# The first feed-forward norm moved, chunk by chunk, into the selective scan

## The diff under test

The norm block goes. The scan's block makes the norm of chunk c inside chunk c + 1, one step at a state: mean (state 6), centring and square (7), variance (8), Ln and Exp (9), the product with 1/std (10), modulation (11), row transposes and their copy (12), logits and their copy (14). The residual add moves from state 6 to state 5. Mean, variance, rows and logits share the output projection's PSUM bank. The last chunk's steps follow in series behind the scan. Rows are stored by the scan block, which waits for the stores; logits come to routing in SBUF. The weight load and its memset move into the block of routing and experts. Both functions of the norm come from one ScalarE table loaded ahead. The selection table is made for 16 rows of states in place of 32.

```diff
-        sel = sb("sel", [96, 32, P], BF16)
+        sel = sb("sel", [96, NS, P], BF16)
...
+        class ChunkNorm:
...
+            def mean(self, pe, c):
+                pe.matmul(bank(self.mean_bank(c)), mean_w[:], x[:, c * CH:(c + 1) * CH],
+                          start=True, stop=True).then_inc(self.mean_ready, 1)
+            def centre(self, dve, c):
+                dve.wait_ge(self.mean_ready, c + 1)
+                if c >= self.ring:
+                    dve.wait_ge(self.h_ready, c - self.ring + 1)
+                dve.tensor_tensor(self.xc[:, c % self.ring, :], x[:, c * CH:(c + 1) * CH], bank(self.mean_bank(c)),
+                                  ALU.subtract).then_inc(self.centred, 1)
+            def square(self, act, c):
+                act.wait_ge(self.centred, c + 1)
+                if c >= self.ring:
+                    act.wait_ge(self.normed, c - self.ring + 1)
+                act.activation(self.sq[:, c % self.ring, :], self.xc[:, c % self.ring, :],
+                               ACT.Square).then_inc(self.squared, 1)
+            def variance(self, pe, c):
+                pe.wait_ge(self.squared, c + 1)
+                pe.matmul(bank(self.var_bank(c)), mean_w[:], self.sq[:, c % self.ring, :],
+                          start=True, stop=True).then_inc(self.var_ready, 1)
+            def root(self, act, c):
+                s = self.sq[:, c % self.ring, :]
+                act.wait_ge(self.var_ready, c + 1)
+                act.activation(s, bank(self.var_bank(c)), ACT.Ln, bias=ln_eps[:]).then_inc(self.log_ready, 1)
+                act.wait_ge(self.log_ready, c + 1)
+                act.activation(s, s, ACT.Exp, scale=-0.5).then_inc(self.rstd_ready, 1)
+            def norm(self, dve, c):
+                k = c % self.ring
+                dve.wait_ge(self.rstd_ready, c + 1)
+                dve.tensor_tensor(self.xc[:, k, :], self.xc[:, k, :], self.sq[:, k, :],
+                                  ALU.mult).then_inc(self.normed, 1)
+            def modulate(self, act, c):
+                act.wait_ge(self.normed, c + 1)
+                act.activation(h[:, c * CH:(c + 1) * CH], self.xc[:, c % self.ring, :], ACT.Identity,
+                               bias=self.shift, scale=self.scale).then_inc(self.h_ready, 1)
+        class RowsOut:
...
+            def turn(self, pe, c):
+                pe.wait_ge(self.norm.h_ready, c + 1)
+                for t in range(TPC):
+                    mm = pe.transpose(bank(self.rows_bank(c))[:, t * P:(t + 1) * P],
+                                      h[:, c * CH + t * P:c * CH + (t + 1) * P], ident[:])
+                mm.then_inc(self.rows_psum, 1)
+            def logits(self, pe, c):
+                pe.wait_ge(self.norm.h_ready, c + 1)
+                for t in range(TPC):
+                    mm = pe.matmul(bank(self.logit_bank(c))[:, t * NE:(t + 1) * NE],
+                                   h[:, c * CH + t * P:c * CH + (t + 1) * P], wg[:, self.layer, :],
+                                   start=True, stop=True, skip_group_check=True)
+                mm.then_inc(self.logit_psum, 1)
+            def take_rows(self, act, c):
+                act.wait_ge(self.rows_psum, c + 1)
+                if c >= self.ring:
+                    act.wait_ge(self.rows_stored[c - self.ring], 16)
+                act.activation(self.rows[:, c % self.ring].rearrange("p t d -> p (t d)"), bank(self.rows_bank(c)),
+                               ACT.Copy).then_inc(self.rows_ready, 1)
+            def take_logits(self, act, c):
+                act.wait_ge(self.logit_psum, c + 1)
+                act.activation(lg[:, c * TPC:(c + 1) * TPC, :].rearrange("p t e -> p (t e)"),
+                               bank(self.logit_bank(c))[:, 0:TPC * NE], ACT.Copy).then_inc(self.logit_ready, 1)
+            def store(self, sp, c):
+                sp.wait_ge(self.rows_ready, c + 1)
+                sp.dma_start(self.dram[c * CH:(c + 1) * CH].rearrange("(t p) d -> p t d", p=P),
+                             self.rows[:, c % self.ring]).then_inc(self.rows_stored[c], 16)
...
+                    if before:
+                        before["sp"](sp)
...
+                    if before:
+                        before["pool"](pool)
                     pool.memset(cum[:, 0:1], 0.0).then_inc(padded, 1)
                     pool.memset(hid[:], 0.0).then_inc(padded, 1)
                     pool.wait_ge(src_ready, 1)
-                    pool.wait_ge(rows_stored, 16 * NC)
+                    if given:
+                        for done in given.rows_stored:
+                            pool.wait_ge(done, 16)
+                    else:
+                        pool.wait_ge(rows_stored, 16 * NC)
...
-                    psl = PS[:, 0:NT * NE].rearrange("p (t e) -> p t e", e=NE)
+                    if given:
+                        dve.wait_ge(given.logit_ready, NC)
+                    psl = lg[:] if given else PS[:, 0:NT * NE].rearrange("p (t e) -> p t e", e=NE)
                     if with_bias:
                         step(dve.tensor_tensor(lg[:], psl, rb[:].unsqueeze(1).broadcast_to([P, NT, NE]), ALU.add))
-                    else:
+                    elif not given:
                         step(dve.tensor_copy(lg[:], psl))
                     left = lg
...
-                YG_AT, PROJECT_AT, X_AT, BIAS_AT = 1, 4, 6, 4
+                YG_AT, PROJECT_AT, X_AT, BIAS_AT = 1, 4, 5, 4
+                MEAN_AT, CENTRE_AT, VAR_AT, ROOT_AT, NORM_AT, OUT_AT, TURN_AT, LOGIT_AT = 6, 7, 8, 9, 10, 11, 12, 14
...
+                norm = ChunkNorm("f0", 0, 3, 4, ctx, lambda c: O_BANK, lambda c: O_BANK, ring=1)
+                rows0 = RowsOut("f0", 0, ctx, norm, lambda c: O_BANK if c < NC - 1 else Y_BANK, lambda c: O_BANK, ring=1)
...
+                            if n == NS - 1 and c > 0:
+                                rows0.store(sp, c - 1)
+                    rows0.store(sp, NC - 1)
+                    for done in rows0.rows_stored:
+                        sp.wait_ge(done, 16)
...
-                        pe.wait_ge(x_added, c + 1)
+                        if c > 0:
+                            pe.wait_ge(rows0.logit_ready, c)
...
+                    def norm_step(c, n):
+                        if n == MEAN_AT:
+                            pe.wait_ge(x_added, c + 2)
+                            norm.mean(pe, c)
+                        elif n == VAR_AT:
+                            norm.variance(pe, c)
+                        elif n == TURN_AT:
+                            rows0.turn(pe, c)
+                        elif n == LOGIT_AT:
+                            pe.wait_ge(rows0.rows_ready, c + 1)
+                            rows0.logits(pe, c)
                     def chunk(c, follows):
                         for n in range(NS):
                             if n in DVE_N:
                                 spread(c, n)
+                            if follows:
+                                norm_step(c - 1, n)
                             if n >= LAG:
                                 add_y(c, n - LAG)
...
                     project(NC - 1)
+                    for n in range(NS):
+                        norm_step(NC - 1, n)
...
+                    act.preload_act_table_set("natural_log_exp_and_others")
+                    def norm_step(c, n):
+                        if n == CENTRE_AT:
+                            norm.square(act, c)
+                        elif n == ROOT_AT:
+                            norm.root(act, c)
+                        elif n == OUT_AT:
+                            norm.modulate(act, c)
+                        elif n == TURN_AT:
+                            rows0.take_rows(act, c)
+                        elif n == LOGIT_AT:
+                            rows0.take_logits(act, c)
...
+                            if c > 0:
+                                norm_step(c - 1, n)
+                    for n in range(NS):
+                        norm_step(NC - 1, n)
...
+                            if n == CENTRE_AT and follows:
+                                norm.centre(dve, c - 1)
+                            if n == NORM_AT and follows:
+                                norm.norm(dve, c - 1)
...
                     add_x(NC - 1)
+                    norm.centre(dve, NC - 1)
+                    norm.norm(dve, NC - 1)
+            return rows0
...
-        layernorm("f0", 0, 3, 4, beside=dict(sp=load_weights, pool=zero_tail,
-                                             pe_end=lambda pe, h_ready: logits(pe, h_ready, 0)))
...
-        moe("f0", 0, H0, 1e-20, False, 5, *weights0, s_w0, 16 * len(loads0), loads=attention_loads)
+        moe("f0", 0, H0, 1e-20, False, 5, *weights0, s_w0, 16 * len(loads0), loads=attention_loads, given=rows0,
+            before=dict(sp=load_weights, pool=zero_tail))
```

(63 more changed lines are left out.)

## The program it belongs to

```python
h = _layernorm(x) * (1 + ca) + sa
x = x + ga * attn(h)          # attn: u, delta, B, C from h, then
    # h_t = exp(delta*A) * h_(t-1) + delta*B*u ; y = sum_n h*C   (16 states n, 256 channels)
    # y * silu(res) @ W_out + b_out
h = _layernorm(x) * (1 + cb) + sb
x = x + gb * moe(h)
    # logits = h @ Wg.T ; scores = softmax(logits) ; w, idx = top_k(scores, 2) ; w /= w.sum()
    # out = sum over the two experts of w * (silu(h@W1.T) * (h@W3.T)) @ W2.T
```

## Baseline

| what | value |
|---|---|
| time, median of 3 runs | 856.81 us |
| profiled execution: its time, its span | 852.95 us, 850.5 us |
| VectorE, GpSimd, TensorE, ScalarE busy, whole span | 533.3, 474.2, 568.5, 341.3 us |
| scan block | from about 75 to 302 us |
| norm block, with logits | 302.3 to 320.9 us |
| routing, first instruction of VectorE to first gather | 321.96 to 341.33 us |
| first transpose of gathered rows on TensorE | 365.63 us |
| in the norm, one of: mean or variance product (8 matmuls, 4 chunks) | 3.67 us for four chunks |
| Ln, Exp, modulation, each of 128x512 | 0.68, 0.62, 0.80 us |
| 16 transposes of rows, copy of 512 rows, store | 3.65, 0.60, 2.5 us |
| GpSimd memset of the w2 tail, of the hidden tile | 2.65, 0.74 us |

### Profiler output for the unedited kernel

The page is one execution under the profiler, slowest core; times in us unless marked ns, Lnnn a source line. Parts: engine busy times, 40 slices in busy tenths (PEclk is TensorE's granted clock), DMA queues, the critical chain, the costliest instruction groups (busy, mean ns, idle before and its releaser), DMA issues. The chain is left out here.

```text
span 850.5 us, 8634 instructions
## 1 busy us (share of the span) xinstructions
PE 568.5 (67%) x2142; PEld 341.2 (40%) x2142; DVE 533.3 (63%) x875; ACT 341.3 (40%) x575; POOL 474.2 (56%) x371
## 2 busy tenths in 40 slices
PE   6770577766677864079999359996747651577772
PEld 3320122222222243057677237884234240466661
DVE  3666999999999737024344346998959362233333
ACT  5765543443434262023333264665213620122332
POOL 2154898998979910227676125774347002277771
PEclk9895789999999985579999688997978955699995
DMA  3000656443353166001111404000000010011115
GB/s 114 4 9 8 136 105 113 109 108 93 97 117 106 50 203 198 19 16 54 46 52 47 112 1 149 0 0 1 0 0 0 1 50 19 9 53 54 50 51 158
DMA packets 43974, 53.39 MB, mean 63 GB/s; under 512 B 6304, under 2 KB 28896, under 8 KB 43552
## 3 DMA queue, kind: packets, MB, share of 16 engines
q1 hardware_dynamic: 38944, 42.70, 19.1%
q0 software_dynamic: 4992, 10.23, 4.1%
HBM read 44.39 MB, written 8.52 MB: 62 GB/s over the span
## 5 line engine op out<-in xcount | busy, mean ns | idle before, releaser
L967 PE MATMUL PS<-prod,ident 128*128 128x512 f32 x256 | 135.0, 658 | 37.4 <-POOL prod L1032 33.0
L1032 POOL TENSOR_TENSOR prod<-st,cs 128x1024 f32<-128x1024 f32 x64 | 149.0, 2354 | 17.4 <-DVE st L1071 17.4
L1071 DVE TENSOR_TENSOR_SCAN st<-PS,st,db 128x512 f32<-128x512 f32 x128 | 155.5, 1265 | 0.0
L1003 ACT ACTIVATE PS<-delta,a_neg 128x512 f32<-128x512 f32 x128 | 88.1, 691 | 113.9 <-DVE st L1071 113.8
L433 POOL DMA_INDIRECT y_rows_f<-ob_f,dest_f x78 | 76.9, 986 | 81.3 <-DVE ob_f L547 62.7
L425 POOL DMA_INDIRECT xb_f<-h_rows_f,src_f x78 | 75.5, 968 | 61.9 <-DVE src_f L520 38.8
L336 PE MATMUL PS<-expert_w,xt_f 128*128 x312 | 102.4, 452 | 0.0
L394 ACT ACTIVATE sg_f<-PS 128x352 f32<-128x352 f32 (+1 forms) x78 | 33.1, 424 | 153.2 <-PE PS L336 153.2
L967 PEld LDWEIGHTS PS<-prod,ident 128*128 128x128 f32 x256 | 50.3, 206 | 98.4 <-POOL prod L1032 51.1
L542 DVE TENSOR_TENSOR hid_f<-sg_f,PS 128x352 f32<-128x352 f32 (+1 forms) x78 | 36.8, 472 | 71.3 <-PE PS L336 51.7
L329 PE MATMUL PS<-ident,xb_f 128*128 128x128 f32 x78 | 25.4, 325 | 77.0 <-issue 51.9
(11 more groups left out here) (254 smaller groups left out, 1054.8 us busy)
## 6 DMA issues: line engine op xcount, KB each, us to landing
cs<-bc_rows SPq DMA_DIRECT2D x64, 256.0 KB, 3.5
bb<-bc_rows SPq DMA_DIRECT2D x20, 256.0 KB, 4.4
yb_f<-y_rows_f SPq DMA_DIRECT2D x16, 256.0 KB, 4.9
expert_w<-in_w SPq DMA_DIRECT2D x2, 1408.0 KB, 7.8
expert_w<-in_w SPq DMA_DIRECT2D x4, 512.0 KB, 10.1
h_rows_f<-rows_f SPq DMA_DIRECT2D x8, 256.0 KB, 2.5
expert_w<-in_w SPq DMA_DIRECT2D x2, 1024.0 KB, 6.6
xb_f<-h_rows_f,src_f POOLq DMA_INDIRECT x78, 2.5
```

The source lines that it names most:

```text
L967: mm = pe.matmul(bank(Y_BANK + j), ident[:], prod[:, n % RP, j, :], start=(n == 0), stop=(n == NS - 1))
L1003: act.activation(bank(DA_BANK + (n % RA) * HV + j), delta[:, j, c * CH:(c + 1) * CH], ACT.Exp, scale=a_neg[:, j, n:n + 1]).then_inc(da_rea ...
L1032: pool.tensor_tensor(prod[:, n % RP], st[:, n], cs[:, n % RC, :].unsqueeze(1).broadcast_to([P, HV, CH]), ALU.mult).then_inc(prod_ready, 1)
L1071: dve.tensor_tensor_scan(st[:, n, j, :], bank(DA_BANK + (n % RA) * HV + j), db[:, n % RB, j, :], initial=st[:, n, j, CH - 1:CH], op0=ALU.m ...
```

## On the chip

New time over old: 1.0304, so slower.

The changed kernel takes 880.83 us (median of 4 runs, 878.68 to 885.70) against 855.35 us for the kernel before, measured beside it: a ratio of 1.0304, 95% interval 1.0246 to 1.0362. It is slower, as forecast, by more than twice the forecast amount and above its range (859 to 874). The profiled execution took 880.68 us, with a span of 878.9 us.

A forecast was written before the change was run, and what follows sets the result against it. VectorE was taken to bound the scan; added work and waits of 1.4 + 4.25 = 5.6 us a chunk, 17 us in three, less 5 us saved, gave +12, shaded to +11: 868 us, range 859 to 874.

The forecast's parts named there:

- the two waits for spreads: In chunks 1 to 3, VectorE's input terms of states 7 and 10 wait about 2.1 and perhaps 0.7 us.
- VectorE as the engine that sets the pace: In the scan, VectorE is busy 53.99 of 55 us a chunk, so work or waits added there lengthen the stage.
- Its own added work: In chunks 1 to 3, the change puts 2 x 0.69 us of VectorE work into each.
- The wait of state 8's scan for its exponential: After centring, ScalarE's square (0.63 us) stands ahead of state 8's exponential (0.69): about 1.45 us of wait a chunk.
- The wait of state 7's input term for its spread: TensorE's mean, awaiting the residual add, and a y sum precede the spread: about 2.1 us of wait a chunk.
- The wait of state 10's input term: On TensorE, the variance and two y sums stand ahead of state 10's spread: perhaps 0.7 us a chunk.
- The saving at the end of the stage: From the last residual add to routing's first reduction, about 15.2 us in place of 20.3, saving 5 us.
- The later weight load: Should cost nothing, as TensorE's first transpose of gathered rows, 24 us after the first gather, waits for neither weights nor rows.

## Afterwards

### Why the direction was right and the size wrong

The main cause, shown by the runs: TensorE takes the norm's mean and variance at places in its program where their inputs are not ready, and the spread that VectorE needs next (the product that lays one state's B out over the partitions, for VectorE's input term) is queued behind them. VectorE, the engine that sets the pace, waited 22.9 us for spreads in the three chunks that carry a norm. With TensorE's mean and variance moved two states later, and nothing else changed, these waits were 2.3 us and the kernel took 860.42 us, 7.6 above the kernel before beside it, where the changed kernel was 25.5 above. TensorE's wait for the residual add alone, put with that add's earlier place into the kernel before, without any norm work in the scan, made it 863.60 us against 852.81. The clock lengthened the waits: TensorE, having stood idle, began each time at its lower clock, and with idle products keeping it busy up to the waits they were 12.3 us.

The step of the prediction that failed is the price of the two waits for spreads: 2.1 and 0.7 us a chunk, 8.4 us in three chunks. The first was worked out with TensorE's times at the full clock, the second only put at "perhaps 0.7 us". They measured 22.9 us. The steps one by one:

- VectorE as the engine that sets the pace: right. Its own added work, two operations of 0.66 and 0.70 us in each of three chunks, was forecast at 4.1 us and measured 4.1.
- The wait of state 8's scan for its exponential, behind ScalarE's square: forecast 1.45 us a chunk, measured 1.37 to 1.38. It was not simply to be had back: with the square moved behind the exponentials, on top of TensorE's move, these waits were gone and the time was 861.32 us against 860.42.
- The wait of state 7's input term for its spread, behind the mean and a y sum (the products that add up one state's results): the mechanism was right, the size failed. It was priced at 2.1 us, with 1.1 us for the mean and 1.7 for the y sum. Measured were 4.60, 4.82 and 4.04 us, because TensorE had stood idle for 6.62 us before, and the mean and the y sum then ran at a granted clock near 0.5, the level of 1.2 GHz. A float32 product of 512 columns then took 0.85 us in place of 0.43: in chunk 1 the mean took 2.08 us and the y sum 3.61, where 1.12 and 1.88 are their times at the full clock.
- The wait of state 10's input term, behind the variance and two y sums: forecast 0.7 us, measured 3.52, 2.15 and 3.24 us, for the same reason. TensorE had waited 5.1 to 5.3 us for the square, and the eight products of the two y sums took 5.69 us in chunk 1 where 3.60 is their time at full clock.
- The clock's part was tried. With fifteen idle products ahead of the mean and nine ahead of the variance the mean took 1.02 to 1.12 us and the y sum 1.88; the waits for spreads fell to 12.3 us and the kernel to 871.79 us, 18.1 above the kernel before beside it. In the one chunk where the variance ran at full speed too, the two waits were 2.61 and 0.52 us, near the 2.1 and 0.7 forecast. Five and three such products ended 2.0 to 2.9 and 1.3 to 1.6 us too early, left the mean at 2.07 to 2.08 us, and gained nothing (882.75 us).
- The saving at the end of the stage: forecast 5 us, measured 4.85. From the last residual add to routing it was forecast at 15.2 us and measured 15.4, with some luck: the terms named for it (the last chunk's norm, the turning and storing of its rows, a block change, two memsets) add up to 14.7, and the norm, priced at 6.8 us, took 7.3.
- The later weight load, forecast to cost nothing: from routing's first reduction to TensorE's first transpose of gathered rows it is 43.4 us in both profiles, and the time rose by 25.5 us where routing had started 26.6 us later, so nothing shows that it cost anything.

Put together: 4.1 of work, 4.1 for the exponential and 22.9 for the spreads, less 4.85 saved, is 26.3 us; the time rose by 25.5 us (855.35 to 880.83). The forecast had 8.4 us for the spreads in place of 22.9, and the 14.5 us between them are its error. A warning lay in the trace before, where a y sum took 3.47 us behind an idle gap of TensorE:

```profile
155.42 3.47 PE L967 MATMUL PS<-prod,ident 128*128 128x512 f32 x4 [2.02 <-POOL prod L1032]
```

It stood in the same chunk as y sums of 1.98 us. Behind the same gap in the next chunk the y sum took 1.98 us, so the trace could warn of the lower clock, but not say when it comes.

The Trainium skill, "TensorE: Matmul & The Clock Gate", section "What's actually happening", says that TensorE's default state is the throttled one and that activity releases it, with levels of 1.2 and 2.4 GHz. The trace agrees: granted clock 0.55 in the 6 us that begin with the mean, and 1.00 in the next six. By that rule alone the work behind each of the two waits would have been priced at the lower level.

### What to carry to other kernels

When work is threaded into a tuned stage, look at each engine's program for what stands behind each new wait, not only at how much idle time the engine has: TensorE was busy 36 to 38 of 53 us a chunk, and still its order cost 18 us of time (25.5 us above the kernel before, 7.6 with two products moved). Idle time off the pacing engine is free only while nothing that the pacing engine needs is queued behind it. Place an instruction where its input is ready by then, even two steps late, and ahead of it whatever the pacing engine needs next. Price TensorE's work behind a wait as long as those here (5.1 to 6.6 us, all six followed by slow products) at the lower clock: 0.85 us instead of 0.43 us for a float32 product of 512 columns.

### What was not expected of the hardware

Added idle matmuls ahead of TensorE's waits shortened the waits of VectorE from 22.9 to 12.3 us and brought the kernel from 25.5 to 18.1 us above the kernel before, because TensorE's clock was up when the mean began. Five matmuls that left a gap of 2.9 us ahead of the mean did not, although the five themselves had run at a granted clock of 1.00 after a gap of 2.43 us. A gap of this length went either way: after 2.44 us in chunk 2 the five took 2.16 us, where they took 1.25 in chunks 1 and 3.

VectorE's product of two SBUF tiles, 0.70 us in the changed kernel, took 1.58 us in two chunks and 6.19 us in one when ScalarE's square had been moved, with GpSimd's products end to end around it. One of those GpSimd stretches, three products, took 7.41 us where three of 2.35 us would be 7.05. In the changed kernel, too, GpSimd ran two products end to end around it, in 5.11 to 5.12 us where two would be 4.70; there GpSimd lost the time, and VectorE's product kept its 0.70 us. No run isolated this. The Trainium skill, "SBUF — State Buffer", section "Who interferes with whom", says that a VectorE instruction with two SBUF inputs contends with a GpSimd instruction that reads SBUF. The Trainium skill, "SBUF — State Buffer", section "SBUF: two separate sides", says that whichever of the two starts first has the shared ports for its whole instruction. The 1.58 us fit that, being 0.88 us above 0.70 and less than one GpSimd product; 6.19 us, longer than two such products, is more than one instruction's hold. It ended 0.56 us after GpSimd's unbroken stretch of work did.
